# Two attentions of one kernel, their units interleaved by one plan

**Profile.** How to read it: one execution, slowest core, us unless ns; L and a number is a source line. 1 busy time by engine, 2 the same in 40 slices (tenths; PEclk the granted TensorE clock), 3 DMA queues, 4 the chain that set the end, 5 groups by cost and what they waited for, 6 DMA issues and landing times.

```text
span 1060.8 us, 24962 instructions
## 1 busy us (share of the span) xinstructions
PE 818.0 (77%) x8455; PEld 390.1 (37%) x8548; DVE 744.2 (70%) x1862; ACT 529.6 (50%) x1085; POOL 401.5 (38%) x355
## 2 busy tenths in 40 slices
PE   6303788788778777848879988787977888999893
PEld 4101333333333333413434444444434434444442
DVE  7996766666655766566768786767767866888771
ACT  3400344344434434524576665665655664676773
POOL 4505577777777775764006000143000160000000
PEclk9755888878877987868979998999999988999996
DMA  8610221211211131133011432114121204131200
GB/s 258 231 59 2 64 51 40 75 38 37 75 38 38 42 91 37 42 120 103 22 52 32 160 90 73 41 34 168 40 86 62 62 21 160 42 102 42 61 22 21
DMA packets 63448, 75.15 MB, mean 71 GB/s; under 512 B 14561, under 2 KB 37616, under 8 KB 63344
## 3 DMA queue, kind: packets, MB, share of 16 engines
q1 hardware_dynamic: 55152, 72.77, 21.5%
q0 software_dynamic: 8192, 1.03, 2.1%
HBM read 31.38 MB, written 29.25 MB: 57 GB/s over the span
## 4 chain that ended last, share of the span: by engine, by line
PE 38%; DVE 9%; issue 6%; POOL 6%; ACT 5%; DMA 4%; SPq 4%; ACTq 0%; DVEq 0%; POOLq 0%
PE vbank L1329 11%; PE sbank L1317 10%; PE mbank L1299 9%; DVE mx_halves L1060 4%; DMA queries<-g_row 2%; PE ybank L1241 2%; ACT probs L788 2%; POOL attention L737 2%; DMA queries<-q_parts 2%; PE xbank L1342 2%; POOL q_sel L722 2%; PE ybank L1374 1%; DVE stats L1100 1%; ACT fin_in L809 1%; SPq L511 1%
## 5 line engine op out<-in xcount | busy, mean ns | idle before, releaser
L1060 DVE TENSOR_REDUCE mx_halves<-mbank 128x1 f32<-128x512 f32 (+1 forms) x768 | 491.1, 684 | 182.8 <-PE mbank L1299 175.6
L788 ACT ACTIVATE probs<-sbank 128x512 f32<-128x512 f32 (+1 forms) x768 | 406.4, 566 | 244.5 <-PE sbank L1317 227.9
L1317 PE MATMUL sbank<-queries,keys 128*128 128x512 bf16 (+1 forms) x677 | 244.8, 398 | 62.8 <-ACT probs L788 32.1
L1329 PE MATMUL vbank<-probs,values 128*32 128x128 f32 (+1 forms) x6144 | 280.9, 289 | 6.0 <-ACT pv_sb L800 5.9
L1299 PE MATMUL mbank<-keys,queries 128*128 128x512 bf16 (+1 forms) x766 | 263.2, 425 | 20.0 <-DVE mx_halves L1060 15.0
L1329 PEld LDWEIGHTS vbank<-probs,values 128*32 128x32 f32 x6144 | 143.7, 113 | 196.2 <-issue 133.7
L722 POOL DMA_INDIRECT q_sel<-q_tokens,indices x128 | 142.5, 1113 | 71.4 <-issue 71.1
L737 POOL DMA_INDIRECT attention<-o_sel,indices x128 | 140.7, 1099 | 71.9 <-issue 36.0
L742 POOL TENSOR_TENSOR var<-mv,eps_t 128x8 f32<-128x8 f32 x12 | 2.4, 201 | 434.4 <-DVE mv L1104 434.4
L1299 PEld LDWEIGHTS mbank<-keys,queries 128*128 128x128 bf16 (+1 forms) x768 | 80.4, 116 | 116.0 <-DVE mx_halves L1060 40.2
L1317 PEld LDWEIGHTS sbank<-queries,keys 128*128 128x128 bf16 x768 | 68.4, 104 | 139.1 <-issue 67.4
(11 more groups left out here) (145 smaller groups left out, 643.7 us busy)
## 6 DMA issues: line engine op xcount, KB each, us to landing
keys<-k_parts SPq DMA_DIRECT2D x64, 192.0 KB
k_parts<-k_part SPq DMA_DIRECT2D x36, 256.0 KB, 2.8
values<-v_all SPq DMA_DIRECT2D x32, 256.0 KB
q_parts<-q_part SPq DMA_DIRECT2D x24, 256.0 KB
queries<-q_parts SPq DMA_DIRECT2D x32, 192.0 KB
values<-v_all SPq DMA_DIRECT2D x32, 128.0 KB
xT<-in_xT SPq DMA_DIRECT2D x7, 512.0 KB, 4.1
k_parts<-q_part SPq DMA_DIRECT2D x12, 256.0 KB, 3.3
```

Source lines behind the costliest of these rows:

```text
L788: act.activation(probs[:, kt % RING, 0:L.nq], sbank[kt % 2][:, 0:L.nq], ACT.Exp, scale=L.scale).then_inc(exp_done, 1)
L1060: dve.tensor_reduce(to, mbank[(2 * q + c) % M_BANKS][0:L.qw, :], AX_X, ALU.max).then_inc(max_red, 1)
L1317: pe.matmul(sbank[kt % 2][:, 0:L.nq], keys[:, s, kt * P:kt * P + P], queries[:, s, q0:q0 + L.nq], start=True, stop=True).then_inc(score_mm, 1)
L1329: ins = pe.matmul(vbank[VW * g:VW * g + VW, 0:w], values[:, s, c:c + VW], probs[:, kt % RING, g * w:g * w + w], start=(kt == 0), stop=(kt ...
```

**Timings so far.**

| what | before |
|---|---|
| median of 3 runs | 1063.2 us (1060.45 to 1064.81) |
| profiled execution, its own time | 1062.73 us |
| its span in the profile | 1060.8 us |
| TensorE matmuls busy | 818.0 us, 77% |
| VectorE busy | 744.2 us, 70% |
| ScalarE busy | 529.6 us, 50% |
| GpSimd busy | 401.5 us, 38% |
| mean granted TensorE clock | 0.862 |

**Computes.**

```python
def first_attention(x):
    Q, K, V = proj(Wq, bq), proj(Wk, bk), proj(Wv, bv)      # (B*16, 1024, 8)
    _, top_idx = top_k(norm(Q, axis=2), 1024 // 5)           # 204 queries a head
    Q_sel = take_along_axis(Q, top_idx[:, :, None], axis=1)
    attn = softmax(einsum('bud,bld->bul', Q_sel, K) * 8 ** -0.5)
    out = zeros(B * 16, 1024, 8).at[:, top_idx].set(einsum('bul,bld->bud', attn, V))
    return merge_heads(out) @ Wo.T + bo

def second_attention(x):          # token quarter e uses the first 128 / 2**e channels
    q, k, v = [einsum('bnm,dm->bnd', layernorm(x)[..., :m], w[:, :m]) + b for each of q, k, v]
    attn = softmax(einsum('bhqd,bhkd->bhqk', q, k) * 128 ** -0.5)
    return nested_projection(einsum('bhqk,bhkd->bhqd', attn, v)) + x

x = layernorm(x + first_attention(x))
x = layernorm(x + second_attention(x))
```

**Modification.** One list of all 96 units replaces the segments, and every engine walks it without loops. The order is now: 8 first-attention units; 12 more, with the middle part of batch 0 in their slots; batch 0 of the second attention with 8 first-attention units, one after every two; batch 1 with the last 4; then batches 2 and 3 by themselves. The middle and final parts are placed by a table. A first-attention unit within the mixed stretches takes its key tiles in pairs on TensorE (`first_unit_in_pairs`). A second set of value tiles, in memory that the prologue is done with, lets two batches' values be there at once; GpSimd clears it. The copy of the guard rows (`guard_copy`) goes from VectorE to ScalarE. The splits of q2 and k2 into three bf16 parts are shared by ScalarE (the two roundings) and GpSimd (the two differences), instead of GpSimd alone (or VectorE, for one batch's k2).

```diff
-PREPARE = [(17, "v", 0), (18, "v", 1)]
-VECTOR_STEPS = {"first": 96, "loop1": 48, "last1": 47, "head2": 50, "loop2": 51, "last2": 47, "end": 1}
-    plan = [("first", 1, {"after": L1, "prepare": True}),
-            ("loop1", B - 1, {"layer": L1, "after": L1, "prepare": True}),
-            ("last1", 1, {"layer": L1, "after": L2, "between": True}),
-            ("head2", 1, {"layer": L2, "after": L2, "between": True}),
-            ("loop2", B - 2, {"layer": L2, "after": L2, "between": True, "finish": True}),
-            ("last2", 1, {"layer": L2, "finish": True}),
-            ("end", 1, {"finish": True})]
+def mixed(twos, ones):
+    out = []
+    for i in range(0, len(twos), 2):
+        out += twos[i:i + 2] + ones[i // 2:i // 2 + 1]
     return out
+ONES = [u for b in range(B) for u in attention(L1, b)]
+SECOND_UNITS = 12
+STRETCHES = [("lead", ONES[:PAIRS]),
+             ("second", ONES[PAIRS:PAIRS + SECOND_UNITS]),
+             ("mix0", mixed(attention(L2, 0), ONES[PAIRS + SECOND_UNITS:][:H2])),
+             ("mix1", mixed(attention(L2, 1), ONES[PAIRS + SECOND_UNITS:][H2:])),
+             ("third", attention(L2, 2)),
+             ("last", attention(L2, 3))]
...
+POOL_AT = {"second": [(3, "deviations", "norm1", 0), (4, "deviations", "stats2", 0), (6, "q_rest", 0), (7, "k_rest2", 0),
+                      (7, "q_last", 0), (8, "k_last", 0)],
...
+FIRST_LOADS = 3
+LOADS_AT = {}
+for l in range(FIRST_LOADS, len(LOADS)):
+    first = LOADS[l][0]
+    freed_at = LOADS[l - RING][-1] + 1 if l >= RING else 0
+    wanted_at = first - (1 if first == START["mix0"] else 0) - UNITS[first].layer.load_lead
+    LOADS_AT.setdefault(max(freed_at, wanted_at + (3 if first == START["mix0"] else 0), 0), []).append(l)
...
+def is_late(w):
+    return w < N and UNITS[w].layer.one and all(UNITS[x].layer.one for x in (w - 2, w - 1) if x >= 0)
+GATHERS = {}
+for w in ONE_AT:
+    if w >= AHEAD:
+        GATHERS.setdefault(w - 2 if is_late(w) else w - 3, []).append(w)
...
+            def first_values():
+                pool.wait_ge(q1_out, B * 16)
+                pool.wait_ge(n2_rdy, 2 * B)
+                pool.memset(v1_all[1], 0.0).then_inc(c_late, 1)
+                pool.wait_ge(c_late, 1)
+                pool.memset(v1_all[1][:, :, :, :, HD1:HD1 + 1], 1.0).then_inc(c_late, 1)
...
+            for u in range(N):
+                if UNITS[u].layer.one and UNITS[u].no1 + 3 < len(ONES):
+                    gather_rows(UNITS[u].no1 + 3)
+                if u and UNITS[u - 1].layer.one:
+                    scatter_rows(u - 1)
+                for name, *what in POOL_STEPS.get(u, ()):
+                    todo[name](*what)
...
+            def guard_copy(u):
+                w = UNITS[u].layer.qw
+                act.wait_ge(x_mm, X_NO["guard", u] + 1)
+                act.activation(g_row[:, u % RING, 0:w], xbank_b[0:GUARD * QTS, 0:w], ACT.Copy).then_inc(x_read, 1)
...
+            def first_unit_in_pairs(u):
+                for k0 in range(0, TT, 2):
+                    pair = (k0, k0 + 1)
+                    for kt in pair:
+                        scores(u, kt)
+                    point(u, k0 // 2)
+                    for kt in pair:
+                        values_behind(u, kt)
+                    if k0 == 2:
+                        for w in GATHERS.get(u, ()):
+                            gather(w)
+                        turn_outputs(u - 1)
+                    if k0 == 4:
+                        turn_guard(u + 1)
+                    slot(u, k0 // 2)
...
+            for u in range(N):
+                if UNITS[u].layer.one and u > START["mix0"]:
+                    first_unit_in_pairs(u)
+                elif UNITS[u].layer.one:
+                    first_unit(u)
+                else:
+                    second_unit(u)
```

More of the change, by code:

```diff
@@ L98 @@
-FINISH = [(7, "ft", 0), (8, "ft", 1), (9, "fo", 0), (10, "fo", 1), (12, "norm4", 0), (14, "norm5", 0)]
-VECTOR_STEPS = {"first": 96, "loop1": 48, "last1": 47, "head2": 50, "loop2": 51, "last2": 47, "end": 1}
[L105 to L185, removed]
@@ L205, in run, with __init__ @@
[L205 to L211, removed]
-    else:
[L213 to L220, removed]
+class Unit:
+    def __init__(self, layer, b, v):
+        self.layer, self.b, self.v = layer, b, v
+        self.q0 = 0 if layer.one else v % 2 * layer.nq
+        self.no1 = b * PAIRS + v if layer.one else None
@@ new lines, in attention @@
+def attention(layer, b):
+    return [Unit(layer, b, v) for v in range(layer.units)]
+def mixed(twos, ones):
+    out = []
+    for i in range(0, len(twos), 2):
+        out += twos[i:i + 2] + ones[i // 2:i // 2 + 1]
+    return out
+ONES = [u for b in range(B) for u in attention(L1, b)]
[6 more added lines that the diff above has]
+             ("last", attention(L2, 3))]
@@ new lines @@
+UNITS = [u for _, units in STRETCHES for u in units]
+N = len(UNITS)
+START, n = {}, 0
+for stretch, units in STRETCHES:
+    START[stretch] = n
+    n += len(units)
+PLACE = {id(u): i for i, u in enumerate(UNITS)}
+UNIT_AT = {(u.layer.one, u.b, u.v): i for i, u in enumerate(UNITS)}
+ONE_AT = [PLACE[id(u)] for u in ONES]
+STEPS_AT = {
[4 rows of a table added]
+               (6, 2, "k_first", 0, 0), (7, 0, "q_second", 0, 0), (7, 1, "v2", 0, 0), (7, 2, "k_second", 0, 0),
[5 rows of a table added]
+              (8, 0, "norm5", 0, 1), (8, 1, "k_first", 0, 3), (8, 1, "q_second", 0, 3), (9, 1, "k_second", 0, 3),
+              (10, 0, "v2", 0, 3), (10, 1, "v2", 1, 3)],
+    "last": [(4, 1, "ft", 0, 2), (5, 0, "ft", 1, 2), (5, 1, "fo", 0, 2), (6, 0, "fo", 1, 2), (7, 0, "norm4", 0, 2),
+             (8, 0, "norm5", 0, 2)]}
@@ new lines, in placed @@
+def placed(table):
+    out = {}
+    for stretch, places in table.items():
+        for off, *what in places:
+            out.setdefault(START[stretch] + off, []).append(what)
+    return out
+POOL_STEPS, DMA_STEPS = placed(POOL_AT), placed(DMAS_AT)
+NORM_NO = {(what[1], what[2]): i for i, what in enumerate(
+    [what for u in sorted(POOL_STEPS) for what in POOL_STEPS[u] if what[0] == "deviations"] + [("deviations", "norm4", B - 1)])}
+LOADS = []
+for place, unit in enumerate(UNITS):
+    if unit.layer.one or unit.v % 2 == 0:
+        LOADS.append([place])
+    else:
+        LOADS[[l for l, x in enumerate(LOADS) if not UNITS[x[0]].layer.one][-1]].append(place)
@@ new lines @@
+LOAD_OF = {place: l for l, x in enumerate(LOADS) for place in x}
+KV_COUNT, CLEARED, incs, clears = [], [], [0] * RING, [0] * RING
+for l, x in enumerate(LOADS):
+    incs[l % RING] += UNITS[x[0]].layer.load_incs
+    clears[l % RING] += 16 * len(x)
+    KV_COUNT.append(incs[l % RING])
+    CLEARED.append(clears[l % RING])
+FIRST_LOADS = 3
[5 more added lines that the diff above has]
+    LOADS_AT.setdefault(max(freed_at, wanted_at + (3 if first == START["mix0"] else 0), 0), []).append(l)
@@ new lines, in is_late @@
+def is_late(w):
[4 more added lines that the diff above has]
+        GATHERS.setdefault(w - 2 if is_late(w) else w - 3, []).append(w)
+POINTS = []
+for u in range(N):
+    points = [[], [], [], []]
+    if is_late(u + 1):
+        points[0].append((u + 1, QTS - 1))
+    w = u + AHEAD
+    if is_late(w):
+        for q in range(QTS - 1):
+            points[q + 1].append((w, q))
+    elif w < N:
+        for q in range(QTS):
+            points[min(q + len(points[0]), 3) if is_late(u + 1) else q].append((w, q))
+    POINTS.append(points)
@@ new lines @@
+X_USES = [("gather", 0), ("guard", 0), ("gather", 1)]
+Y_USES = [x for part in FIRST_STEPS for x in part]
+for u in range(N):
+    gathers = [("gather", w) for w in GATHERS.get(u, ())]
+    turn = [("turn", u - 1)] if u else []
+    guard = [("guard", u + 1)] if u + 1 < N else []
+    X_USES += gathers + turn + guard if UNITS[u].layer.one else guard + gathers + turn
+    for j in range(len(UNITS[u].layer.slot_kt)):
+        Y_USES += [x for x in STEPS.get((u, j), ()) if x[0] in BANK_STEPS]
+X_USES += [("turn", N - 1)]
@@ L223, in build @@
+Y_USES += [x for x in END_STEPS if x[0] in BANK_STEPS]
+X_NO = {x: i for i, x in enumerate(X_USES)}
+Y_NO = {x: i for i, x in enumerate(Y_USES)}
 def build(nc, t_in, out):
@@ L384, in half_no @@
[L384 to L400, removed]
@@ L636, in body @@
-            def body(seg):
-                if seg.name == "first":
-                    for b in range(B):
-                        store_q1(b)
-                    store_k1(0)
-                    prepared(seg)
-                    for u in range(3):
-                        load_unit(*seg.unit(u))
-                    for b in range(1, B):
-                        store_k1(b)
-                    guard_rows(seg, 0)
-                elif seg.name == "end":
-                    store_output(seg)
-                else:
-                    units(seg)
@@ new lines, in _ @@
+            for b in range(B):
+                store_q1(b)
+            store_k1(0)
+            for l in range(FIRST_LOADS):
+                load_unit(l)
```

(173 more changed lines are left out.)

950 lines of the change are left out of this document (354 added, 596 removed), and 9 rows, old and new, of the table STEPS_AT.

**Estimate beforehand.** The prediction took GpSimd to bound the 32 first-attention units and TensorE, with VectorE feeding its banks back, the second attention. 1063 - 31 - 18 = 1014 us, less a little for loops, gave 1011 us, range 985 to 1040.

**Effect.**

| | before | after |
|---|---|---|
| median | 1061.8 us (1057.0 to 1064.8, 4 runs) | 1028.6 us (1026.9 to 1037.4, 4 runs) |
| profiled execution, its own time | 1062.7 us | 1029.5 us |
| its span | 1060.8 us | 1027.7 us |

The account below looks back on a forecast made before the run.

Parts of the forecast that it names:

- GpSimd sets the pace of the first-attention units at 11.24 us; a moved one costs about 8.6, which gives 31 us.: First-attention units: eight indirect DMAs repeat after 11.24 us; 12 inserted between second-attention pairs save 2.6 us each, 31 us.
- The first projection spreads over 12 units, the wait ahead of the second attention is filled, and 18 of 29 us come back.: Last first-attention batch: 29 us beyond 31 steps of 11.24 us, mostly beside GpSimd's norms and q2 splits; 18 us return.
- Copies and splits moved to ScalarE are worth about zero, the loops a little.: Whole kernel: ScalarE has slack for copies and splits, about zero; removed loops take the forecast from 1014 to 1011 us.
- Mixed units lose 5 us each to late key loads and queues: Mixed stretches: keys loaded one 8 us unit ahead, queued work; 12 triples losing 5 us give 1070 us; slower, chance 0.06.

**Why the prediction was right in direction and wrong in two of its steps.**

**What made the kernel faster.** Moving 12 of the 32 first-attention units between second-attention ones. With all 32 first and the rest of the change kept, the kernel took 1056.4 us against 1028.6 us: 27.8 of the 32.5 us (1061.1 to 1028.6). The remaining 4.7 us are the one list without loops, the splits, the copy of the guard rows and the value tiles together. The order works in two ways of about equal size: it leaves room for the middle parts (13.0 us), and the first-attention units themselves take less between second-attention ones (the other 14.7 us, of which the traces show 11).

**Where the 27.8 us come from.** Nearly half is room for the middle parts. A batch's middle part is a chain over four engines (projection, statistics, norm on GpSimd, normalising on ScalarE, and again), put into the slots of other units, and each engine takes its queue in order. With 24 or 20 units to a batch instead of 16, the two norms stand three units apart instead of one, and the steps around them likewise further apart. With the middle parts packed again and the mixed order kept, the kernel took 1041.7 us, 13.0 more; TensorE's waits for exponentials grow from 0.7 to 9.8 us in the first of the two batches, all its waits from 29.1 to 35.3 us. In the profiled executions the two batches took 10.9 us more. The other 14.7 us (1056.4 - 1041.7) are the order itself. By the traces a first-attention unit without slot work takes 10.7 us among its like and 9.2 to 10.2 us, about 9.8, between second-attention ones (the intervals from one output copy to the next, in the four such units of the first mixed batch), 12 x 0.9 = 11 us. Which of its waits its neighbours fill was not isolated.

**"GpSimd sets the pace of the first-attention units at 11.24 us; a moved one costs about 8.6, which gives 31 us."** The size was nearly right, 27.8 measured and 8.5 us added by each moved unit, but that was luck, and the step failed: a moved unit takes 9.8 us, and its 8.5 hold what the middle parts gain by their spacing. Nor does the 8.6 follow from the clocks that it was drawn from: 11.24 x 0.79 / 0.93 is 9.5 us, which would have made 21 us of the 31. And the clock did not come from the mixing: with all first-attention units first, the last 12 of them already ran at 0.91, against 0.94 in the mixed stretch. With half of the scatters left out, six indirect DMAs a unit instead of eight, the last 12 units took 127.8 us by themselves against 128.4, and the first 8 units, in the mixed order, 73.8 against 72.0. GpSimd's queue was nearly full, and the chain of waits ran through it; but a unit's own path (maxima, guard rows, their DMA, next scores) is as long, 10 to 11 us. The eight DMAs' 11.24 us were read from a place where GpSimd was catching up after the last norms and taken for a bound that all units share; the first 8 units, with all eight DMAs each, took 72.0 us for seven, 10.3 each. Relief of GpSimd can be up to 8 of the 27.8 us: with half of the scatters the two orders differ by 19.4 us (1043.7 and 1024.3). Those 8 us are medians of few runs that spread over up to 11 us, and they don't lie in the moved units' own pace: by the traces 4 of them are one unit of the mixed order, in which TensorE waited 3.29 us for an operation of VectorE that took 2.94 us instead of 0.20.

**"The first projection spreads over 12 units, the wait ahead of the second attention is filled, and 18 of 29 us come back."** Nothing came back; this is where the forecast's missing time went. By the moved units' 10.7 us, the last 8 units before (116.4 us from output copy to output copy) held 116.4 - 8 x 10.7 = 31 us of excess. The 12 units that have the middle part after took 173.0 - 128.4 = 45 us of excess. About 8 of these are two value projections that stood elsewhere before (each such unit took about 3.9 us more than its neighbours), so 37 against 31. The wait ahead of the second attention was filled only in part: TensorE still stood idle for 4.87 us until batch 0's queries came, and the last of the 12 units took 15.2 us, against 10.1 where 12 more first-attention units follow it:

```profile
345.93 1.03 PE L1188 MATMUL mbank<-keys,queries 128*128 128x512 bf16 x2 [4.87 <-DMA queries<-q_parts]
```

And in-order waits came in ahead of it: four scatters, then the norm, then ScalarE, then TensorE, which stood 5.21 us at one of them. With the norms ahead of the scatters in GpSimd's queue the kernel took 1022.4 us, 6.2 less, and the stretch 162.9 us; with half of the scatters the stretch took 159.4 us. GpSimd's queue does cost time, but where something urgent stands in it.

**"Copies and splits moved to ScalarE are worth about zero, the loops a little."** The terms summed to 3 us, and all of it together measured 4.7. With the guard copy back on VectorE the kernel took 1033.8 us, 5.2 more with a spread of 11 us, so that part stays open. So does the splits' part, and it need not be zero. In the kernel before, TensorE's longest wait near the end of the first-attention units, 10.60 us, has VectorE's small operations on a unit's gathered rows in front of it, and these took over 2 us each (their medians are 0.22, 0.20 and 0.22 us) while GpSimd split q2:

```profile
456.26 2.14 POOL L686 TENSOR_TENSOR rest<-q,q_part 128x1024 f32<-128x1024 f32 x1
456.32 2.15 DVE L1049 CAST q_slots<-q_sel 102x96 bf16<-102x96 f32 x1
458.47 2.34 POOL L688 TENSOR_TENSOR q_part<-rest,ones_t 128x1024 bf16<-128x1024 f32 x1
458.50 2.36 DVE L1050 TENSOR_TENSOR q_rest<-q_sel,q_slots 102x32 f32<-102x32 f32 x1
460.89 2.12 POOL L690 TENSOR_TENSOR q_part<-rest,q_part 128x1024 bf16<-128x1024 f32 x1
460.90 2.19 DVE L1051 CAST q_slots<-q_rest 102x64 bf16<-102x64 f32 x1
463.53 0.55 PE L1262 MATMUL xbank<-ident_b,q_slots 102*96 102x102 bf16 x4 [10.60 <-DVE q_slots L1052]
```

In the changed kernel these three never took over 0.48 us; the subtraction after them took 2.19 us once, at 465.92 us. No run put the splits back, so what this gave is not known.

**"Mixed units lose 5 us each to late key loads and queues" (the way to the other side).** Not seen. In the first mixed batch TensorE's listed waits have none for a unit's keys; the one late load is that of the 4.87 us, ahead of the first second-attention unit. The pairs of key tiles, which the prediction left out of its sum, are not shown to be worth anything: with the tiles one by one the kernel took 1032.7 us (1030.8 to 1034.4), within the spread of the changed kernel's own runs (1026.9 to 1037.4).

**The sum.** 31 + 18 + 3 = 52 us were forecast and 27.8 + 4.7 = 32.5 measured. That the forecast came within 18 us is part luck: one term stood for other causes that add up to nearly its size, and the range's upper side, 29 us above the forecast, was wide enough for the lost 18.

**What to carry to other kernels.**

An engine that is nearly full and lies on the chain of waits is not yet the bound: take a quarter of its work away and see. Here it was level with the unit's own path, and the stretch of 12 units kept its time. When a long chain over in-order engines is threaded through other work, look at its spacing as well as at its order (13.0 and 14.7 us here): put each step where its input has long been ready, and put the short urgent operation ahead of the long ones in the queue that it shares. A unit's cost is a property of its neighbours; compare it by the whole stretch.

**What was not expected of the hardware.**

Two things. TensorE's granted clock was lower where it waited for others. In the changed kernel it was 0.93 in the first 8 units, and 0.76 in the stretch with batch 0's middle part, where TensorE was held up by waits of up to 5.21 us:

```profile
240.00:280.00 40.00, 27.51 (x231) 12.22 (x230) 18.87 (x55) 19.92 (x47) 27.83 (x29) 0.76 0.12 26
280.00:320.00 40.00, 34.82 (x247) 14.89 (x250) 17.56 (x47) 17.87 (x36) 27.39 (x23) 0.63 0.19 51
```

From 240 to 280 us TensorE had 27.51 busy microseconds of 40; in the 40 us after them it was busy for 34.82 with hardly more matmuls (247 against 231), at a clock of 0.63, a mean between its two levels (1.2 and 2.4 GHz). Part of that is other work, the projections of k2 and v2. But the same matmuls took longer too, the scores (128x408) 481 ns against 433 and those with the values 337 ns against 303. So part of the rise in TensorE's busy share is clock and not work. With the norms ahead of the scatters the clock of the whole stretch was 0.80; with all first-attention units first and the norms left where they were it was 0.79 to 0.80.

The other is VectorE beside GpSimd. Its operations of 0.2 us on a unit's gathered rows took 2.15, 2.36 and 2.19 us in the kernel before, each of them beginning and ending within 0.1 us of an operation of GpSimd on 128x1024 numbers (the lines above). With half of the scatters left out and the mixed order, the subtraction of the three took 2.94 us once, with GpSimd at work on the split of k2. The trace lists no wait for it: it shows as a long duration.
